# A graph attention layer on one core: the destinations' three-part logits, twelve narrow products or four wider ones

## The chip, the cores and the metric

The kernel runs on one core of a Trainium2 chip. The metric is device time in microseconds for one execution. Of the core's engines four compute here: TensorE (PE), VectorE (DVE), ScalarE (ACT) and GpSimd (POOL); SyncE (SP) issues transfers.

## The reference

3125 nodes with 256 features and 50000 edges, sorted by destination. A layer norm is followed by a graph attention with 4 heads of 64, a linear attention mix, and a gelu feed-forward for the better half of the tokens. The change sits in the graph attention:

```
h = einsum('ni,hio->hno', xn, W)
attn_src = einsum('hno,hod->hn', h, a_src);  attn_dst = einsum('hno,hod->hn', h, a_dst)
e = attn_src[:, src] + attn_dst[:, dst]
e = where(e >= 0, e, 0.2 * e) * edge_weight
e_exp = exp(e - max(e));  alpha = e_exp / (segment_sum(e_exp, dst)[:, dst] + 1e-10)
out = segment_sum(h[:, src] * alpha, dst)
```

## The kernel before

Ahead of the loop (to about 123 us) tokens are normalised and projected in 25 blocks of 128 nodes, rows of 260 numbers (256 of h, 4 of attn_src) are stored to a table in HBM, and the linear mix is multiplied. After the loop (from about 620 us) come the division by the sums, the second layer norm and the feed-forward.

Between them the edges are worked in 98 groups of 512 (`TILES` = 4 columns of 128 edges). The loop body holds 8 groups (`LISTS`); every engine runs its own program over it, in a fixed written order, held together by semaphores:

- POOL (L383) gathers the source rows of a group from the table into `G`, four indirect transfers a group. `G` is a ring of four groups (`RING`): the gathers of group g wait for the messages of group g - 4.
- DVE, in step q: `messages(q)` multiplies gathered rows by the exponentials (L936); `visit` makes the one-hot matrix of destinations (L998, `oh`), then the running maximum of the next group (`group_max`, L930), then adds the sums of the group before to the accumulators (`add_last`, L941). Inside that visit stands `add` of group q + 2 (L911): it waits for the gather and for the expanded destination logits and adds the two into `et`. Then come leak (L915), weight (L919), the maximum of the group (L923, `rm`) and `columns(q + 3)`, which compares destinations with the 128 nodes of a block (L870, and L882 for each further block) into `ohT`.
- PE, in step q: `sums(q)` multiplies one-hot by messages, the first of four tiles, then `spread` (L479, the running maximum to all partitions), then the other three (L483); `turn(q + 2)` transposes the maxima (L472); `expand(q + 3)` brings the destinations' logits to the edges: a product with zeros clears the place in PSUM (L460), and `add_dst` (L452) adds products for each block that the group touches.
- ACT takes the spread maximum (L666, L667) and makes the two sets of exponentials (L671, L672) for which the next messages wait; then the factors by which older sums are rescaled (L645 to L658).

The destinations' logits are held as three bf16 parts (`ad3`, 128 x 25 blocks x 3 parts x 4 heads) whose sum is the float32 value. `add_dst` multiplies each part apart and lets PSUM add the parts, since all three products go to the same 4 columns.

Of the kernel before, what the change touches and what calls it, by code (L numbers as in the profile page):

```python
# [6 lines left out]
P = 128  # L7
# [4 lines left out]
ALU = mybir.AluOpType  # L12
ACT = mybir.ActivationFunctionType
AX = mybir.AxisListType
# [5 lines left out]
TILES = 4  # L20
RING = 4
# [4 lines left out]
def gps_layer(nc, x_in, src_in, dst_in, ew_in, gw_in, gas_in, gad_in, wqkv_in, wout_in, bout_in,  # L26
# [22 lines left out]
    HF = HEADS * OUT_F  # L49
    ROW = HF + HEADS  # L50
# [6 lines left out]
    GE = TILES * P  # L57
# [16 lines left out]
    with ExitStack() as ctx:  # L74
        def sb(name, shape, dt=F32):
            return ctx.enter_context(nc.sbuf_tensor(name, shape, dt))

        def sem(name):
            return ctx.enter_context(nc.semaphore(name))

        ps = ctx.enter_context(nc.psum_tensor("ps", [P, 8, 512], F32))
# [32 lines left out]
        zrow = sb("zrow", [1, 2 * P], BF16)  # L114
        ad3 = sb("ad3", [P, NB, 3, HEADS], BF16)
# [15 lines left out]
        G = sb("G", [P, RING, TILES, ROW])  # L131
# [6 lines left out]
        ohT = sb("ohT", [P, 2, GE], BF16)  # L138
# [35 lines left out]
        S = {}  # L174
        for name in ("constants_ready y_weighted gelu_table masks_ready k_padding_zero wqkv_loaded "
                     "block_iota_ready kmax_of_batch sp_go gp_go dve_go act_go deviation_ready b_out_loaded "
                     "w_loaded late_weights_loaded a_loaded w_times_a w_a_ready stats_ready mean_var_ready "
                     "rstd_ready xn_ready xn_turned xnT_ready h_projected rows_staged attn_dst_v_taken "
                     "kq_projected kq_taken b_out_added dst_loaded table_steps tables_stored ranges_loaded "
                     "last_dst_loaded padding_loaded attn_dst_split kmax_steps k_exp ksum_steps ek_turned "  # L180
                     "ek_taken context_summed context_taken c2_multiplied c2_taken mix_multiplied mix_added "
                     "edge_max logit_sum logit_leaky logit_weighted max_turned running_max max_spread "
                     "max_copied exp_ready messages_ready columns_last columns_block attn_dst_last "
                     "attn_dst_block onehot_last onehot_block summed_last summed_block added_last added_block "
                     "added_first sums_split factor_last factor_block factor_first max_kept_first "
                     "max_kept_last max_kept_block final_factors denominator_steps x1_steps weight_ready "
                     "weights_turned weights_taken weights_stored weights_spread counted rank_steps xn2_added "
                     "xn2_ready xn2_turned xn2T_ready hidden_ready gelu_ready y_ready y_taken out_staged "
                     "split_steps acc_zeroed iota_taken").split():
            S[name] = sem("s_" + name)  # L190
# [43 lines left out]
        def blocks_of(eng, regs, slot):  # L234
            return tuple(eng.snap(r, min_val=0, max_val=NB - 1) for r in regs[slot])
# [99 lines left out]
        def _(gp):  # L335
# [13 lines left out]
            gp.memset(ctxT[:, :], 0.0).then_inc(S["constants_ready"], 1)  # L349
            gp.memset(acc[:, :, :], 0.0).then_inc(S["acc_zeroed"], 1)  # L350

            for name, c in dict(attn_dst_last=1, logit_sum=1, logit_leaky=1, logit_weighted=1, edge_max=1, max_turned=2, running_max=2,
                                exp_ready=3, max_spread=3, max_copied=3, messages_ready=3, onehot_last=3, summed_last=4, factor_last=4,
                                max_kept_last=4, added_last=5, columns_block=1, attn_dst_block=1, onehot_block=1, summed_block=1,
                                added_block=1, factor_block=1, max_kept_block=1, added_first=1, factor_first=1, max_kept_first=1,
                                sums_split=2).items():
                gp.sem_inc(S[name], c)
# [44 lines left out]
        def _(pe):  # L402
# [24 lines left out]
            for t in range(NB):  # L427
# [3 lines left out]
                for kc in range(KC):  # L431
                    m = pe.transpose(ps[:, t % 2, kc * P:(kc + 1) * P], xn[:, t % BODY, kc * P:(kc + 1) * P], ident[:, :])
# [14 lines left out]

            def add_dst(p, b, columns):

                for k in range(TILES):  # L450
                    for j in range(3):
                        m = pe.matmul(ps[:, p, 4 * k:4 * k + 4], ohT[:, columns, k:GE:TILES], ad3[:, bass.ds(b, 1), j, :].rearrange("p a h -> p (a h)"),  # L452
                                      start=False, stop=False, skip_group_check=True)
                return m

            def expand(q, ready):

                first, _, last = blocks_of(pe, regs, q)
                p = q % 2
                pe.matmul(ps[:, p, 0:16], zrow[:, 0:P], zrow[:, 0:16], start=True, stop=False, skip_group_check=True)  # L460
                with pe.If(first < last):
                    with pe.Fori(first, last) as b:
                        pe.reg_add(expanded, expanded, 1)
                        pe.wait_ge(S["columns_block"], expanded)
                        add_dst(p, b, 1).then_inc(S["attn_dst_block"], 1)
                pe.wait_ge(S["columns_last"], ready)
                add_dst(p, last, 0).then_inc(S["attn_dst_last"], 1)
# [18 lines left out]
            def sums(q, between):  # L486

                _, start, last = blocks_of(pe, regs, q)
                p = q % 2
                pe.wait_ge(S["messages_ready"], n)  # L490
                pe.wait_ge(S["added_last"], n)
                with pe.If(start < last):
                    with pe.Fori(start, last) as b:
                        pe.wait_ge(S["added_block"], visited)
                        pe.reg_add(visited, visited, 1)
                        pe.wait_ge(S["onehot_block"], visited)
                        add_messages(p).then_inc(S["summed_block"], 1)
                pe.wait_ge(S["added_block"], visited)
                pe.wait_ge(S["onehot_last"], n)
                add_messages(p, [0])  # L500
                between()
                add_messages(p, range(1, TILES)).then_inc(S["summed_last"], 1)

            load_ranges(pe, regs, cursor, 0)
            load_ranges(pe, regs, cursor, 2)
            expand(0, 1)

            for t in range(NB + 2):
# [15 lines left out]
            spread(0, 3)  # L524
            turn(1, 3)
            expand(2, 3)
            pe.wait_ge(S["context_taken"], MIX_HEADS)
            pe.wait_ge(S["late_weights_loaded"], 16 * 9)
# [208 lines left out]
        def _(dve):  # L737
# [38 lines left out]
            for s in range(2):  # L776
                m = dve.tensor_reduce(wbig[:, :, HF + s * HEADS:HF + (s + 1) * HEADS], aprod[:, s, :, :].rearrange("p c (h o) -> p c h o", h=HEADS), AX.X, ALU.add)
# [18 lines left out]
            for t in range(NB):  # L796
                i, j = t // BODY, t % BODY
# [99 lines left out]
            def logits(q, ready, g=None):  # L897


                p = q % 2  # L900
                e = et[:, p, 0:16]
                e16 = e.rearrange("p (k h) -> p k h", k=TILES)

                def add():
                    if q % RING == 0:
                        dve.reg_add(rows, rows, 16 * TILES)
                    dve.wait_ge(s_g[q % RING], rows)
                    if g == NG - 1:
                        dve.wait_ge(S["padding_loaded"], 48)
                    dve.wait_ge(S["attn_dst_last"], ready)  # L910
                    dve.tensor_tensor(e16, ps[:, p, 0:16].rearrange("p (k h) -> p k h", k=TILES), G[:, q % RING, :, HF:ROW], ALU.add).then_inc(S["logit_sum"], 1)  # L911

                def leak():
                    dve.wait_ge(S["logit_sum"], ready)
                    dve.scalar_tensor_tensor(out=e, in0=e, scalar=NEG_SLOPE, in1=e, op0=ALU.mult, op1=ALU.max).then_inc(S["logit_leaky"], 1)  # L915

                def weight():
                    dve.wait_ge(S["logit_leaky"], ready)
                    dve.tensor_tensor(e16, e16, wtr[:, q, :].unsqueeze(2).to_broadcast([P, TILES, HEADS]), ALU.mult).then_inc(S["logit_weighted"], 1)  # L919

                def reduce():
                    dve.wait_ge(S["logit_weighted"], ready)
                    dve.tensor_reduce(rm[:, p:p + 1], e, AX.X, ALU.max).then_inc(S["edge_max"], 1)  # L923
                return add, leak, weight, reduce
# [241 lines left out]
```

## Time and profile before

| | us |
|---|---|
| median of 3 runs | 829.38 (820.99 to 830.68) |
| profiled execution, its own time | 831.26 |
| span of the profiled execution, first to last instruction | 829.2 |
| PE busy in it | 698.8 |
| DVE busy | 594.7 |
| POOL busy | 466.6 |
| ACT busy | 247.1 |

The lines of the profile name the engine, the line of the kernel, the operation, what is written and read (out<-in), and the shapes; times are microseconds unless marked ns. Idle time before an instruction is named after what ended it, where a semaphore tells; "issue" stands for time in which the engine waited for nothing that the profile shows. [...]

### The profile page before, as it was taken

Reading aid. Unit: us, or ns where it says so; the run is one execution under the profiler, and the core shown is the slowest. Engines: PE = TensorE matmul, PEld = TensorE weight load, DVE = VectorE, ACT = ScalarE, POOL = GpSimd, SP = SyncE. Lnnn points to the kernel's source line nnn. Section 1 sums busy time; section 2 is a strip of 40 time slices with the busy share of each in tenths; the row PEclk is TensorE's granted clock in tenths of the full one; section 3 lists DMA queues with packets and bytes.
Section 4 is the critical chain, followed back from the end, with each engine's and each line's share of the span. In section 5 each row is a group of like instructions: output and inputs, shape, how many; then the busy total and the mean of one; then the engine's idle time right before and its main releaser. Section 6 shows DMA issues by size and latency. Waiting matters only on the chain.

```text
span 829.2 us, 18805 instructions
## 1 busy us (share of the span) xinstructions
PE 698.8 (84%) x4369; PEld 537.4 (65%) x4370; DVE 594.7 (72%) x1631; ACT 247.1 (30%) x1013; POOL 466.6 (56%) x512
## 2 busy tenths in 40 slices
PE   3799689877878788879888888789867989999995
PEld 2577566654555565656565656566647879999994
DVE  7665267765767676766676767677769982989895
ACT  1222502222322223322232323233333422333331
POOL 5233437777777777777776777777701260333332
PEclk9999786887887878876586968787878999999998
DMA  6255415655655555655555656566400002000000
GB/s 209 58 184 79 93 53 126 142 137 133 138 131 135 134 135 136 141 128 129 129 133 125 134 135 136 126 137 138 107 21 1 1 2 80 26 33 28 26 26 22
DMA packets 104814, 82.60 MB, mean 100 GB/s; under 512 B 67133, under 2 KB 91566, under 8 KB 104561
## 3 DMA queue, kind: packets, MB, share of 16 engines
q0 software_dynamic: 18816, 52.21, 24.4%
q1 hardware_dynamic: 85873, 29.16, 16.6%
q14 instruction: 100, 0.82, 0.3%
q8 instruction: 25, 0.41, 0.2%
HBM read 74.47 MB, written 6.84 MB: 98 GB/s over the span
## 4 chain that ended last, share of the span: by engine, by line
PE 44%; issue 18%; DVE 18%; DVEq 6%; DMA 4%; ACT 3%; POOL 3%; SPq 2%; ACTq 2%; POOLq 0%
PE ps L483 17%; PE ps L564 8%; PE ps L577 8%; DVE oh L998 4%; PE ps L417 3%; POOL G L383 3%; DVEq L231 3%; PE ps L479 3%; DMA G<-htab,srcr 2%; DVE msg L936 2%; PE ps L423 2%; DVE wprod L1094 1%; DMA x<-in_x 1%; DVE G L1077 1%; ACTq L231 1%
## 5 line engine op out<-in xcount | busy, mean ns | idle before, releaser
L383 POOL DMA_INDIRECT G<-htab,srcr x392 | 372.2, 949 | 158.3 <-issue 133.5
L483 PE MATMUL ps<-msg,oh 128*128 128x260 f32 x784 | 298.6, 518 | 73.8 <-DVE oh L998 73.2
L483 PEld LDWEIGHTS ps<-msg,oh 128*128 128x128 f32 x784 | 174.1, 245 | 103.9 <-issue 78.5
L936 DVE TENSOR_TENSOR msg<-G,ps 128x1024 f32<-128x1024 f32 x98 | 119.2, 1216 | 45.1 <-issue 29.6
L564 PEld LDWEIGHTS ps<-xnT,w 128*128 128x128 f32 x800 | 98.0, 201 | 3.8 <-issue 1.8
L564 PE MATMUL ps<-xnT,w 128*128 128x128 f32 x800 | 98.5, 284 | 2.1 <-ACT wide L727 1.6
L666 ACT ACTIVATE negR<-ps 128x1 f32<-128x1 f32 x98 | 16.8, 171 | 257.8 <-PE ps L479 244.0
L577 PE MATMUL ps<-w,wide 128*128 128x256 f32 x400 | 90.4, 380 | 1.2 <-DVE acc L1101 1.2
L998 DVE TENSOR_TENSOR oh<-ps,dmr 128x512 f32<-128x512 f32 x98 | 67.3, 687 | 21.2 <-issue 19.9
L577 PEld LDWEIGHTS ps<-w,wide 128*128 128x128 f32 x400 | 74.3, 190 | 10.4 <-issue 1.4
L396 POOL TENSOR_SCALAR G<-acc,mw 128x256 f32<-128x256 f32 x25 | 23.1, 923 | 99.4 <-DVE mw L1134 90.2
L452 PE MATMUL ps<-ad,ohT 128*128 x1464 | 72.5, 175 | 5.1 <-DVE ohT L870 1.7
L452 PEld LDWEIGHTS ps<-ad,ohT 128*128 128x128 bf16 x1464 | 63.1, 118 | 9.9 <-issue 6.3
L479 PEld LDWEIGHTS ps<-rg,ones 1*128 1x128 f32 x196 | 34.7, 220 | 41.2 <-issue 41.1
L727 ACT ACTIVATE wide<-ps,b 128x128 f32<-128x128 f32 x200 | 54.2, 389 | 3.5 <-PE ps L564 3.4
L389 POOL TENSOR_TENSOR x<-x,acc 128x256 f32<-128x256 f32 x25 | 22.0, 885 | 54.5 <-DVE acc L1087 54.5
L1129 DVE TENSOR_SCALAR_CACHE_REDUCE kq<-kq,wtok 128x3125 f32<-128x3125 f32 (+24 forms) x25 | 46.6, 1866 | 0.0
L1126 DVE TENSOR_SCALAR_CACHE_REDUCE kq<-kq,wtok 128x128 f32<-128x128 f32 (+23 forms) x24 | 44.9, 1871 | 0.0
L870 DVE TENSOR_SCALAR ohT<-dstb,nodeid 128x512 bf16<-128x512 uint16 x98 | 38.6, 393 | 8.7 <-issue 7.4
L941 DVE SCALAR_TENSOR_TENSOR acc<-acc,fsc,ps 128x260 f32 x74 | 35.2, 475 | 13.2 <-issue 10.3
L417 PE MATMUL ps<-wbig,xnT 128*128 128x392 f32 x100 | 40.1, 526 | 4.3 <-DVE adv L765 4.2
L479 PE MATMUL ps<-rg,ones 1*128 1x1 f32 x196 | 43.1, 287 | 0.0
(139 smaller groups left out, 805.5 us busy)
## 6 DMA issues: line engine op xcount, KB each, us to landing
dstb<-dstu_d SPq DMA_DIRECT2D x98, 128.0 KB
G<-htab,srcr POOLq DMA_INDIRECT x392
htab<-hst SPq DMA_DIRECT2D x25, 130.0 KB, 2.6
out<-G SPq DMA_DIRECT2D x24, 128.0 KB, 1.7
x<-in_x SPq DMA_DIRECT2D x4, 640.0 KB, 8.5
w<-in_L_ffn_w SPq DMA_DIRECT2D x4, 512.0 KB
kq<-w_d SPq DMA_DIRECT2D x1, 1600.0 KB, 6.3
dmr<-dstm_d SPq DMA_DIRECT2D x98, 2.0 KB
```

The costliest lines, as they stand in the source:

```text
L383: gp.indirect_dma_start(G[:, q % RING, k, :], None, htab, bass.IndirectOffsetOnAxis(ap=srcr[:, q, k:k + 1], axis=0)).then_inc(s_g[q % RING ...
L417: m = pe.matmul(ps[:, 2 + b, 0:HW], xnT[:, t % BODY, kc, :], wbig[:, kc, :], start=(kc == 0), stop=(kc == KC - 1))
L452: m = pe.matmul(ps[:, p, 4 * k:4 * k + 4], ohT[:, columns, k:GE:TILES], ad3[:, bass.ds(b, 1), j, :].rearrange("p a h -> p (a h)"), start=F ...
L479: pe.matmul(ps[:, 5, 0:1], ones[:, :], rg[:, q % 2:q % 2 + 1], start=True, stop=True).then_inc(S["max_spread"], 1)
L483: m = pe.matmul(ps[:, 3 + p, 0:ROW], oh[:, p, k, :], msg[:, p, k, :], start=(k == 0), stop=(k == TILES - 1))
L564: m = pe.matmul(ps[:, 2 + half, (c % 4) * P:(c % 4 + 1) * P], w1[:, kc, c * P:(c + 1) * P], xnT[:, t % BODY, kc, :], start=(kc == 0), stop ...
L577: m = pe.matmul(ps[:, 4 + t % 3, 0:D], hT[:, t % 2, c, :], w2[:, c, :], start=(c == 0), stop=(c == FC - 1))
L727: m = act.activation(hT[:, t % 2, c, :], ps[:, 2 + half, (c % 4) * P:(c % 4 + 1) * P], ACT.Gelu_apprx_tanh, bias=b1[:, c:c + 1])
L936: dve.tensor_tensor(msg[:, p, :, 0:HF].rearrange("p k (h o) -> p k h o", h=HEADS), G[:, q % RING, :, 0:HF].rearrange("p k (h o) -> p k h o ...
L998: dve.tensor_tensor(oh[:, q % 2, :, :], iotap.unsqueeze(1).to_broadcast([P, TILES, P]), dmr[:, q, :].unsqueeze(2).to_broadcast([P, TILES, ...
L1126: dve.tensor_scalar(junk[:, 0:lo], wrow[:, 0:lo], wt, 0.0, ALU.is_ge, ALU.add, accum_out=cnt[:, t, 0:1]).then_inc(S["counted"], 1)
L1129: dve.tensor_scalar(junk[:, lo:N], wrow[:, lo:N], wt, 0.0, ALU.is_gt, ALU.add, accum_out=cnt[:, t, 1:2]).then_inc(S["counted"], 1)
```

## The change

The three parts of a block are multiplied side by side: one product with 12 columns for each of the four tiles, in place of three with 4. The place in PSUM that is cleared grows from 16 to 48 columns. VectorE then sums the three parts in a reduction of its own (48 numbers a partition into 16) and adds the gathered source logits to the result, behind a wait on a new semaphore `parts_summed`. The semaphore's start value is set beside the others (two lines, not shown).

```diff
@@ -447,17 +447,17 @@
 
             def add_dst(p, b, columns):
 
+
                 for k in range(TILES):
-                    for j in range(3):
-                        m = pe.matmul(ps[:, p, 4 * k:4 * k + 4], ohT[:, columns, k:GE:TILES], ad3[:, bass.ds(b, 1), j, :].rearrange("p a h -> p (a h)"),
-                                      start=False, stop=False, skip_group_check=True)
+                    m = pe.matmul(ps[:, p, 12 * k:12 * k + 12], ohT[:, columns, k:GE:TILES], ad3[:, bass.ds(b, 1), :, :].rearrange("p a j h -> p (a j h)"),
+                                  start=False, stop=False, skip_group_check=True)
                 return m
 
             def expand(q, ready):
 
                 first, _, last = blocks_of(pe, regs, q)
                 p = q % 2
-                pe.matmul(ps[:, p, 0:16], zrow[:, 0:P], zrow[:, 0:16], start=True, stop=False, skip_group_check=True)
+                pe.matmul(ps[:, p, 0:48], zrow[:, 0:P], zrow[:, 0:48], start=True, stop=False, skip_group_check=True)
                 with pe.If(first < last):
                     with pe.Fori(first, last) as b:
                         pe.reg_add(expanded, expanded, 1)
@@ -908,7 +908,9 @@
                     if g == NG - 1:
                         dve.wait_ge(S["padding_loaded"], 48)
                     dve.wait_ge(S["attn_dst_last"], ready)
-                    dve.tensor_tensor(e16, ps[:, p, 0:16].rearrange("p (k h) -> p k h", k=TILES), G[:, q % RING, :, HF:ROW], ALU.add).then_inc(S["logit_sum"], 1)
+                    dve.tensor_reduce(e16, ps[:, p, 0:48].rearrange("p (k j h) -> p k h j", k=TILES, j=3), AX.X, ALU.add).then_inc(S["parts_summed"], 1)
+                    dve.wait_ge(S["parts_summed"], ready)
+                    dve.tensor_tensor(e16, e16, G[:, q % RING, :, HF:ROW], ALU.add).then_inc(S["logit_sum"], 1)
 
                 def leak():
                     dve.wait_ge(S["logit_sum"], ready)
```

On PE, where the loop's `expand` stands, after the transposition of the maxima. `ps` is PSUM, `ohT` the compared destinations, and the rows from the first branch on are the products of a block that is not the group's last. Before:

```order
L472 MATMUL ps<-ident,rm 1x128 [waits s_edge_max]
L460 MATMUL ps<-zrow 128x16
L461 COMPARE_AND_BRANCH
L462 UNCONDITIONAL_BRANCH
L462 ISA
L452 ISA [waits s_columns_block]
L452 MATMUL ps<-ad,ohT 128x4
L452 ISA
L452 MATMUL ps<-ad,ohT 128x4
L452 ISA
L452 MATMUL ps<-ad,ohT 128x4 x10
```

and with the change, to the same place:

```order
L472 MATMUL ps<-ident,rm 1x128 [waits s_edge_max]
L460 MATMUL ps<-zrow 128x48
L461 COMPARE_AND_BRANCH
L462 UNCONDITIONAL_BRANCH
L462 ISA
L452 ISA [waits s_columns_block]
L452 MATMUL ps<-ad,ohT 128x12 x4
```

Twelve products and two register instructions among them have become four products; nothing else of PE's program stands elsewhere.

On VectorE, from the one-hot of a group that stays in one block to the maximum of the group two ahead. `gathered2` tells of a landed gather, `oh` is the one-hot, `et` holds the logits, `rm` their maximum. Before:

```order
L998 TENSOR_TENSOR oh<-ps,dmr 128x512
L930 TENSOR_SCALAR rj,rg<-ps,rg 1x128 [waits s_max_turned]
L911 TENSOR_TENSOR et<-ps,G 128x16 [waits s_attn_dst_last,gathered2]
L996 UNCONDITIONAL_BRANCH
L915 SCALAR_TENSOR_TENSOR et<-et 128x16 [waits s_logit_sum]
L876 COMPARE_AND_BRANCH [waits s_list3,s_attn_dst_last]
L919 TENSOR_TENSOR et<-et,wtr 128x16 [waits s_logit_leaky]
L923 TENSOR_REDUCE rm<-et 128x1 [waits s_logit_weighted]
```

and with the change (later lines have moved down by two):

```order
L1000 TENSOR_TENSOR oh<-ps,dmr 128x512
L932 TENSOR_SCALAR rj,rg<-ps,rg 1x128 [waits s_max_turned]
L911 TENSOR_REDUCE et<-ps 128x16 [waits s_attn_dst_last,gathered2]
L913 TENSOR_TENSOR et<-et,G 128x16 [waits s_parts_summed]
L998 UNCONDITIONAL_BRANCH
L917 SCALAR_TENSOR_TENSOR et<-et 128x16 [waits s_logit_sum]
L876 COMPARE_AND_BRANCH [waits s_list3,s_attn_dst_last]
L921 TENSOR_TENSOR et<-et,wtr 128x16 [waits s_logit_leaky]
L925 TENSOR_REDUCE rm<-et 128x1 [waits s_logit_weighted]
```

One instruction has been added in front of the addition, and both waits of the addition now stand in front of the reduction.

## Rows read from the trace of the kernel before

**Rows 1.** The page: span; engines' busy time, share, instructions; clock in 40 slices:

```profile
span 829.2 us, 18805 instructions
PE 698.8 (84%) x4369; PEld 537.4 (65%) x4370; DVE 594.7 (72%) x1631; ACT 247.1 (30%) x1013; POOL 466.6 (56%) x512
PEclk9999786887887878876586968787878999999998
```

**Rows 2.** Groups by line, 125 to 603.1 us: busy, mean, idle before, releasers:

```profile
L383 POOL DMA_INDIRECT G<-htab,srcr x376 | 356.8, 949 | 133.8 <-issue 109.0 <-DVE msg L936 24.8
```

**Rows 3.** Gathers on POOL in time: start, us, instruction, idle before:

```profile
125.13 0.94 POOL L383 DMA_INDIRECT G<-htab,srcr  x1 [12.75 <-DVE msg L936]
...
376.40 0.95 POOL L383 DMA_INDIRECT G<-htab,srcr  x1 [0.30 <-issue]
379.19 0.94 POOL L383 DMA_INDIRECT G<-htab,srcr  x1 [1.84 <-issue]
...
450.92 0.94 POOL L383 DMA_INDIRECT G<-htab,srcr  x1 [1.91 <-DVE msg L936]
...
602.07 0.95 POOL L383 DMA_INDIRECT G<-htab,srcr  x1 [0.30 <-issue]
```

**Rows 4.** Waits, 124 to 604 us: who for whom, us, times, longest:

```profile
PE ps L483 <- DVE oh L998: 70.2, 56, 3.9
...
DVE msg L936 <- issue: 29.6, 10, 3.6
...
POOL G L383 <- DVE msg L936: 24.8, 30, 12.7
...
DVE msg L936 <- ACT ps L672: 13.0, 33, 1.3
...
DVE et L911 <- DMA G<-htab,srcr: 5.0, 6, 2.1
```

**Rows 5.** One group in time, VectorE and PE, where PE comes last:

```profile
384.57 0.68 DVE L998 TENSOR_TENSOR oh<-ps,dmr 128x512 f32<-128x512 f32 x1
...
388.74 1.22 DVE L936 TENSOR_TENSOR msg<-G,ps 128x1024 f32<-128x1024 f32 x1 [0.66 <-ACT ps L672]
...
385.73 0.56 PE L452 MATMUL ps<-ad,ohT 128*128 x12
386.15 1.21 PE L483 MATMUL ps<-msg,oh 128*128 128x260 f32 x2
387.29 0.58 PE L479 MATMUL ps<-rg,ones 1*128 1x1 f32 x2
```

**Rows 6.** Another group in time, VectorE, where VectorE comes last:

```profile
330.86 0.17 DVE L911 TENSOR_TENSOR et<-ps,G 128x16 f32<-128x16 f32 x1
331.06 0.18 DVE L915 SCALAR_TENSOR_TENSOR et<-et 128x16 f32<-128x16 f32 x1
...
332.42 0.33 DVE L870 TENSOR_SCALAR ohT<-dstb,nodeid 128x512 bf16<-128x512 uint16 x1
332.68 1.21 DVE L936 TENSOR_TENSOR msg<-G,ps 128x1024 f32<-128x1024 f32 x1
```

**Rows 7.** Groups by line, whole span, shapes apart:

```profile
L452 PE MATMUL ps<-ad,ohT 128*128 x1464 | 72.5, 175 | 5.1 <-DVE ohT L870 1.7 <-DVE ohT L882 1.7 <-issue 1.5
...
L460 PE MATMUL ps<-zrow 1*128 1x16 bf16 x98 | 17.8, 182 | 6.7 <-issue 6.7
...
L911 DVE TENSOR_TENSOR et<-ps,G 128x16 f32<-128x16 f32 x98 | 16.1, 164 | 13.0 <-DMA G<-htab,srcr 12.9
...
L923 DVE TENSOR_REDUCE rm<-et 128x1 f32<-128x16 f32 x98 | 15.9, 162 | 0.9
...
L835 DVE TENSOR_REDUCE kmaxs<-kq 128x1 f32<-128x640 f32 x4 | 3.3, 820 | 1.2 <-ACT kq L604 1.2
```

**Rows 8.** Two stretches: us, each engine's busy time, clock, DMA share:

```profile
244.00:364.00 120.00, 99.91 (x636) 69.11 (x636) 84.65 (x249) 34.28 (x162) 90.17 (x96) 0.80 0.57 135
364.00:484.00 120.00, 104.33 (x636) 71.22 (x636) 85.78 (x247) 36.28 (x166) 87.78 (x93) 0.72 0.58 131
```

More of the change, by code:

```diff
@@ L181, in gps_layer @@
                      "ek_taken context_summed context_taken c2_multiplied c2_taken mix_multiplied mix_added "
-                     "edge_max logit_sum logit_leaky logit_weighted max_turned running_max max_spread "
+                     "edge_max parts_summed logit_sum logit_leaky logit_weighted max_turned running_max max_spread "
                      "max_copied exp_ready messages_ready columns_last columns_block attn_dst_last "
@@ L350, in _ @@
             gp.memset(acc[:, :, :], 0.0).then_inc(S["acc_zeroed"], 1)
-            for name, c in dict(attn_dst_last=1, logit_sum=1, logit_leaky=1, logit_weighted=1, edge_max=1, max_turned=2, running_max=2,
+            for name, c in dict(attn_dst_last=1, parts_summed=1, logit_sum=1, logit_leaky=1, logit_weighted=1, edge_max=1, max_turned=2, running_max=2,
                                 exp_ready=3, max_spread=3, max_copied=3, messages_ready=3, onehot_last=3, summed_last=4, factor_last=4,
```

## The prediction

> **What bounds the kernel now.** I read the page first, then the gathers on POOL, then who waits for whom in the loop over groups, and last two single groups in order of time. The page gives one core, a span of 829.2 us, PE busy for 84% of it, VectorE 72%, and a granted clock that is near full before and after the loop and wavers within it [rows 1]. The share of PE tempts one to call the kernel bound by PE. The loop says otherwise.
>
> From 125.1 to 603.1 us POOL issues 376 gathers, four for each of 94 groups, at 949 ns each [rows 2], one every 1.25 us: 0.95 of work and 0.30 of issue [rows 3]. That pace alone is 376 x 1.249 = 469.6 us. The stretch really takes 356.8 + 133.8 less the 12.75 before the first gather, 477.9 us [rows 2, 3]. The 8.3 us between the two are: waits for a freed slot, that is for messages of four groups earlier, 24.8 - 12.75 - 29 x 0.30 = 3.4 us [rows 4]; the rest, about 5 us, is issue time over the usual 0.30, as the 1.84 us at 379.19 [rows 3]. So POOL paces the loop to within 2%, and nothing in the diff touches a gather.
>
> Beside it runs a second cycle of nearly the same length: messages on VectorE, one-hot, the first tile of sums on PE, the spread maximum, two exponentials on ScalarE, the next messages. VectorE waits for a gather to land only 6 times (5.0 us), and POOL for messages little more [rows 4]: the two cycles are matched within a few microseconds in 478, with a ring of four groups between them. Within the second cycle the lead changes. Of the 94 groups, messages wait for ScalarE's exponentials in 33 (13.0 us, 0.39 each) and 10 times for VectorE's own next code (29.6 us, some 3 us each, where the loop jumps back); in the other 51 VectorE itself comes last. PE waits for the one-hot in 56, so in 38 PE comes last [rows 4].
>
> **The change part by part.**
>
> *Products.* An expansion's twelve products take 0.56 us [rows 5] and one takes 0.175 [rows 7], so they follow each other at (0.56 - 0.175)/11 = 0.035 us. They have 4 columns; the zeroing product has 16 and takes 182 ns against 175 [rows 7], 7 ns for 12 columns, so 12 columns in place of 4 cost about 5 ns. Four products then take 0.175 + 3 x 0.035 = 0.28 us and each expansion saves 0.28 (if the pitch grew with the columns to twice itself, it would still save 0.17). There are 1464/12 = 122 expansions [rows 7]: 34 us of PE time.
>
> *Zeroing.* 32 more columns, by the same 7 ns for 12, cost 19 ns in each of 98: 1.8 us of PE time, less than a tenth of the saving.
>
> *The new reduction.* The trace of before has no reduction of 48 elements into 16. From below: 162 ns for 16 elements into 1. From above the slope to the 640-element one, (820 - 162)/624 = 1.05 ns an element [rows 7], gives 162 + 32 x 1.05 = 196 ns; twice the slope, for the strided read, 230. It reads PSUM as the addition does now at 164 ns [rows 7], so PSUM adds nothing that I can see. The add then waits for it; such a dependent pair starts 0.20 apart at 0.17 of work [rows 6], so 0.03 for the wait. That makes 0.19 to 0.26; I take 0.24 us, 98 times, 23.5 us of VectorE time. The addition stays, with SBUF in place of PSUM; I cost that at nothing, the rows of small operations being all 0.16 to 0.18.
>
> [...]
>
> *Where the 0.24 lands.* Queued behind it on VectorE are the leak, weight, maximum and columns of the group two and three ahead, and then the messages of the next group. Where VectorE is last, the next messages are 0.24 later, as at 332.42 to 332.68, where they follow the columns with no pause [rows 6]. Where VectorE pauses for its code, the pause starts later too. That is (51 + 10) x 0.24 = 14.6 us on the second cycle. In the 33 groups that wait 0.39 on average the pause covers it.
>
> *Where the 0.28 lands.* At 385.25 the one-hot is done and PE begins sums only at 386.15, behind the products; the messages then wait 0.66 for ScalarE [rows 5]. There 0.28 is gained. It counts where PE is last (38) and ScalarE is last afterwards (33). If the two were independent, 38 x 33/94 = 13 groups, 3.7 us; at most 33 x 0.28 = 9.2. I take 5. In the other groups PE only waits longer for the one-hot.
>
> *Sum.* The second cycle gets 14.6 - 5 = 9.6 us longer (5.4 to 14.6). The 5.0 us in which VectorE waits for gathers swallow that much; the remainder delays the freed slots and so the gathers: +4.6, of which the ring takes a little. I take +4 us, 831.3 + 4 = 835 in the profiled execution's terms. That execution (831.26) lies 1.9 above the median of 829.38, so the forecast is **833 us**. The work ahead of the loop has three expansions and two additions, of opposite sign and 0.3 us each at most; after the loop nothing changes.
>
> **The rivals.**
>
> *PE's saving shows.* For it: 34 us of PE time saved against 23.5 added on VectorE, and PE is last in 38 groups. If the whole cycle got shorter, POOL would still take 469.6 + 5 us: only the 3.4 us of its waits can go, and a little around the loop. 831.3 - 4.5 - 1.9 = 825 us.
>
> *VectorE becomes the bound* (the other side). If every one of the 98 additions delays the next messages, because pauses of VectorE stand where the delay has already been passed on, 23.5 less the 5.0 that gather waits absorb, 18.5 us, go through: 848 us, slower by 2.2%. It decides once VectorE's waits for ScalarE (13.0 us) are gone. Against it: 33 pauses of 0.39 are larger than 0.24.
>
> [...]
>
> **How the numbers follow.** Forecast 0.64 (its own range 827 to 841), PE's saving 0.18, VectorE bound 0.10, clock 0.08. The range: from 822, the 825 less the scatter of the three times shown (821.0 to 830.7 round 829.4), to 846, which leaves out the upper half of the two slow cases. Over 2%, 16.6 us, is about what a measurement here tells from no change. Faster by that needs 813, below POOL's pace with everything else as it is: 0.03. Slower needs 846: most of VectorE bound, half of the clock, 0.12. Same: 0.85.
>
> **What would show it.** The reduction should stand at 0.19 to 0.23 us, four products at about 0.28. POOL's gathers should still come every 1.25 us, with its waits for messages up from 3.4 us by some 4. VectorE's waits for ScalarE should shrink from 13.0 us and PE's waits for the one-hot grow from 70.2. The forecast is wrong if the gathers themselves get shorter or longer, if the mean clock in the loop moves by more than 0.05, or if the pauses of 3 us at the loop's jump change.

## The result, and the profile after

The changed kernel takes 858.78 us (median of 4 runs, 854.35 to 861.27) against 829.17 for the kernel before (4 runs, 820.99 to 830.68): a ratio of 1.0364, 95% interval 1.0318 to 1.0410. The forecast was 833, with a range up to 846, and 0.12 for slower by over 2%. It was wrong: the kernel is slower by 3.6%, beyond the range.

The profiled execution took 854.35 us, the lowest of the four, so the trace shows 23.1 us of the 29.6 by which the medians differ; the other 6.5 no kept trace shows. First the page, to be laid beside [rows 1]; the last line is the queue q14, read as the one that brings VectorE its instructions (packets, MB), since edits of VectorE's program alone take it to 110 packets (f2) and to 83 (g1):

```profile
span 852.5 us, 16708 instructions
PE 659.8 (77%) x3393; PEld 494.7 (58%) x3394; DVE 611.4 (72%) x1729; ACT 246.9 (29%) x1013; POOL 466.9 (55%) x512
PEclk9899879787869787668887776776788999999998
q14 instruction: 111, 0.90, 0.3%
```

PE is busy 39 us less, VectorE 17 us more, POOL the same. Of before, the same queue moved:

```profile
q14 instruction: 100, 0.82, 0.3%
```

The rows of the touched lines, by line and shape, whole span (count, busy us, mean ns), to be laid beside [rows 7]:

```profile
L452 PE MATMUL ps<-ad,ohT 128*128 x488 | 35.0, 181 | 7.3 <-issue 2.4 <-DVE ohT L882 2.0 <-DVE ohT L870 1.7
...
L460 PE MATMUL ps<-zrow 1*128 1x48 bf16 x98 | 19.6, 200 | 6.5 <-issue 6.5
...
L911 DVE TENSOR_REDUCE et<-ps 128x16 f32<-128x48 f32 x98 | 19.2, 196 | 17.5 <-DMA G<-htab,srcr 17.3
...
L913 DVE TENSOR_TENSOR et<-et,G 128x16 f32<-128x16 f32 x98 | 17.4, 177 | 3.4
```

These are as forecast. The loop is not. POOL's gathers (124 to 630 us) and the waits of the same stretch, to be laid beside [rows 2, 4]:

```profile
L383 POOL DMA_INDIRECT G<-htab,srcr x376 | 357.1, 950 | 158.9 <-issue 106.2 <-DVE msg L938 52.7
```

```profile
PE ps L483 <- DVE oh L1000: 123.4, 73, 7.1
...
POOL G L383 <- DVE msg L938: 52.7, 46, 13.6
...
DVE msg L938 <- issue: 35.1, 10, 4.2
DVE oh L1000 <- issue: 32.9, 33, 1.7
...
DVE msg L938 <- ACT ps L672: 8.0, 17, 0.7
...
DVE et L911 <- DMA G<-htab,srcr: 6.0, 8, 1.8
```

A gather still takes 0.95 us. The stretch from the first gather to the last was 477.9 us and is now 357.1 + 158.9 - 13.6 = 502.4: 24.5 more, all of it POOL waiting for messages, 52.7 us in place of 24.8. Who made the messages late? VectorE's waits for ScalarE fell from 13.0 to 8.0. What grew are the two rows named "issue", in which VectorE waits for nothing that a semaphore shows: messages 29.6 to 35.1, one-hots 19.9 to 32.9, together 18.5 us. In time they look like this. VectorE of before at one of the jumps back (start, duration, instruction, idle before it), then after:

```profile
283.51 1.22 DVE L936 TENSOR_TENSOR msg<-G,ps 128x1024 f32<-128x1024 f32 x1 [2.92 <-issue]
284.65 0.69 DVE L998 TENSOR_TENSOR oh<-ps,dmr 128x512 f32<-128x512 f32 x1
```

```profile
286.44 0.54 DVE L870 TENSOR_SCALAR ohT<-dstb,nodeid 128x512 bf16<-128x512 uint16 x1
291.06 1.22 DVE L938 TENSOR_TENSOR msg<-G,ps 128x1024 f32<-128x1024 f32 x1 [4.08 <-issue]
293.85 0.69 DVE L1000 TENSOR_TENSOR oh<-ps,dmr 128x512 f32<-128x512 f32 x1 [1.57 <-issue]
```

Before, the one-hot followed the messages without a pause, 1.14 us from start to start. Now there is a **second pause** of 1.57 us between them, and the first one is 4.08 in place of 2.92. The jump comes nine times. Over the nine, messages to one-hot is 2.5 to 3.0 us everywhere and was 1.14 everywhere; the first pause averages 3.85 (34.7/9) and was 3.27. What it does to PE and to POOL, in the same places:

```profile
294.68 1.21 PE L483 MATMUL ps<-msg,oh 128*128 128x260 f32 x2 [7.13 <-DVE oh L1000]
```

```profile
293.13 0.94 POOL L383 DMA_INDIRECT G<-htab,srcr  x1 [1.27 <-DVE msg L938]
```

The instruction packets arrive as the pauses do. In the 7 us from the jump to the one-hot (287 to 294) VectorE's queue brought three packets; before, in the 5 us of the same piece (280 to 285), two:

```profile
q14 instruction: 3, 0.02, 1.3%
```

```profile
q14 instruction: 2, 0.02, 1.3%
```

Per pass of the loop it brought eight packets in place of seven, in each of the eight stretches between the nine jumps (one of each, 286 to 327.8 us with the change and 278.5 to 318.6 before):

```profile
q14 instruction: 8, 0.07, 0.5%
```

```profile
q14 instruction: 7, 0.06, 0.5%
```

The addition stands in three branches of a group, so the reduction makes each group of the body three instructions longer and its 8 groups 24. Ahead of the body stand two additions and 8 groups written out, the first of them with two such branches: 2 + 2 + 7 x 3 = 25. So two theories stood against each other.

- **Place**: where VectorE's loop body lies among the packets decides the pauses, whatever the added instructions do.
- **Work**: the reduction itself, on a cycle with no slack, costs the 25 to 30 us (the rival "VectorE becomes the bound").

### The profile page after: what moved, and what is told of

It reads as the page before. It is cut to its first block, busy times and chain, and to the rows that moved or that the text cites. A ratio compares the mean times of both kernels' runs of the same rounds, so it can differ in the third digit from the quotient of the medians.

```text
span 852.5 us, 16708 instructions
## 1 busy us (share of the span) xinstructions
PE 659.8 (77%) x3393; PEld 494.7 (58%) x3394; DVE 611.4 (72%) x1729; ACT 246.9 (29%) x1013; POOL 466.9 (55%) x512
## 3 DMA queue, kind: packets, MB, share of 16 engines
q0 software_dynamic: 18816, 52.21, 23.6%
## 4 chain that ended last, share of the span: by engine, by line
PE 34%; issue 23%; DVE 22%; DVEq 8%; DMA 5%; POOL 3%; SPq 2%; ACT 2%; ACTq 1%; POOLq 0%
PE ps L483 10%; PE ps L564 8%; PE ps L577 7%; DVEq L231 4%; PE ps L417 3%; DVE oh L1000 3%; DMA G<-htab,srcr 3%; POOL G L383 3%; PE ps L423 2%; DVE msg L938 2%; DVE acc L943 2%; PE ps L479 1%; DVE rj L932 1%; DVE wprod L1096 1%; DMA x<-in_x 1%
## 5 line engine op out<-in xcount | busy, mean ns | idle before, releaser
L483 PE MATMUL ps<-msg,oh 128*128 128x260 f32 x784 | 295.2, 513 | 126.0 <-DVE oh L1000 125.6
L938 DVE TENSOR_TENSOR msg<-G,ps 128x1024 f32<-128x1024 f32 x98 | 119.3, 1217 | 44.7 <-issue 35.1
L564 PEld LDWEIGHTS ps<-xnT,w 128*128 128x128 f32 x800 | 95.7, 197 | 4.0 <-issue 2.0
L564 PE MATMUL ps<-xnT,w 128*128 128x128 f32 x800 | 96.2, 280 | 2.3 <-ACT wide L727 1.8
L1000 DVE TENSOR_TENSOR oh<-ps,dmr 128x512 f32<-128x512 f32 x98 | 67.4, 687 | 34.9 <-issue 32.9
L396 POOL TENSOR_SCALAR G<-acc,mw 128x256 f32<-128x256 f32 x25 | 23.1, 924 | 98.3 <-DVE mw L1136 89.1
L479 PEld LDWEIGHTS ps<-rg,ones 1*128 1x128 f32 x196 | 34.7, 220 | 42.6 <-issue 42.5
L921 DVE TENSOR_TENSOR et<-et,wtr 128x16 f32<-128x16 f32 x98 | 17.6, 180 | 33.3 <-DVE et L917 32.4
L365 POOL TENSOR_TENSOR x<-x,boutb 128x256 f32<-128x256 f32 x25 | 18.1, 732 | 41.7 <-DVE xn L757 41.7
L712 ACT ACTIVATE xnT<-ps 128x256 f32<-128x256 f32 x25 | 9.6, 384 | 108.1 <-PE ps L554 108.1
L870 DVE TENSOR_SCALAR ohT<-dstb,nodeid 128x512 bf16<-128x512 uint16 x98 | 36.4, 372 | 6.2 <-issue 5.3
```

What stands on the lines that cost most here:

```text
L479: pe.matmul(ps[:, 5, 0:1], ones[:, :], rg[:, q % 2:q % 2 + 1], start=True, stop=True).then_inc(S["max_spread"], 1)
L483: m = pe.matmul(ps[:, 3 + p, 0:ROW], oh[:, p, k, :], msg[:, p, k, :], start=(k == 0), stop=(k == TILES - 1))
L564: m = pe.matmul(ps[:, 2 + half, (c % 4) * P:(c % 4 + 1) * P], w1[:, kc, c * P:(c + 1) * P], xnT[:, t % BODY, kc, :], start=(kc == 0), stop ...
L870: dve.tensor_scalar(ohT[:, 0, :], dstb[:, q, :], nodeid[:, bass.ds(last, 1)], None, ALU.is_equal).then_inc(S["columns_last"], 1)
L938: dve.tensor_tensor(msg[:, p, :, 0:HF].rearrange("p k (h o) -> p k h o", h=HEADS), G[:, q % RING, :, 0:HF].rearrange("p k (h o) -> p k h o ...
L1000: dve.tensor_tensor(oh[:, q % 2, :, :], iotap.unsqueeze(1).to_broadcast([P, TILES, P]), dmr[:, q, :].unsqueeze(2).to_broadcast([P, TILES, ...
```

## The experiments

Each was timed in three rounds (g2 in five) against the kernel before on the same chip. A ratio compares with the times of before from that chip; the first row has the median from the result. Pauses are the two rows "issue" of the waits, messages and one-hots; POOL's waits are those for messages.

| kernel | median us | ratio (95%) | pauses, us | POOL's waits, us |
|---|---|---|---|---|
| before | 829.2 | 1 | 29.6 + 19.9 | 24.8 |
| the change | 858.8 | 1.0364 (1.0318 to 1.0410) | 35.1 + 32.9 | 52.7 |
| e1: before, body 25 later | 848.2 | 1.0242 (1.0213 to 1.0272) | 29.0 + 37.3 | 42.7 |
| f1: before, body 153 later | 848.5 | 1.0229 (1.0186 to 1.0272) | 29.4 + 37.0 | 38.6 |
| f2: before, laid out as the change | 854.4 | 1.0287 (1.0217 to 1.0357) | 35.7 + 32.6 | 49.9 |
| h1: before, end alone 24 later | 826.7 | 0.9992 (0.9951 to 1.0032) | 29.0 + 20.4 | 19.9 |
| e2: change, body 128 later than before's | 829.4 | 1.0003 (0.9969 to 1.0036) | 28.5 + 19.2 | 22.5 |
| f4: change, body 110 later | 831.7 | 1.0042 (1.0016 to 1.0068) | 28.5 + 19.6 | 23.1 |
| e3: reduction alone, laid out as the change | 859.2 | 1.0400 (1.0331 to 1.0469) | 36.0 + 31.9 | 53.6 |
| f3: the same, body 128 later | 832.9 | 1.0055 (1.0021 to 1.0090) | 28.3 + 19.8 | 27.7 |
| e4: products alone | 824.4 | 0.9959 (0.9928 to 0.9991) | 29.6 + 19.2 | 22.5 |
| g1: before, VectorE's loop written out | 822.7 | 0.9921 (0.9895 to 0.9947) | 0.4 + 19.1 | 22.0 |
| g2: change, VectorE's loop written out | 823.3 | 0.9934 (0.9909 to 0.9959) | 0.3 + 18.9 | 23.6 |
| g3: change, half the jumps | 829.9 | 1.0012 (0.9986 to 1.0038) | 13.1 + 25.2 | 28.6 |

### The place without the change, and the change without the place

The first pair keeps one and drops the other. e1 is the kernel before with 25 instructions on VectorE ahead of the loop; each counts up a semaphore for which nobody waits any more, and they run once.

```diff
+            for _ in range(25):
+                dve.sem_inc(S["dve_go"], 1)
             for operation in logits(0, 2):
```

> The kernel before, with 25 instructions that only count a semaphore added to VectorE's program at a place ahead of the loop where it waits 6.0 us for the first gather. Nothing is computed differently; VectorE's loop code starts 25 instructions later in its program, as it does with the change (its end then 25 later, where the change has 49). Theory A (placement: the longer pauses after the jump back, 29.6 + 19.9 us of idle before messages and one-hot in the trace of before against 35.1 + 32.9 after, come from where the loop's code lies): the two rows rise to about 35 + 33 us and the time to 842 to 850 us. Theory B (the reduction itself lengthens VectorE's cycle, and the pauses only show it): 829 us, both rows as before. Theory C (placement, but the loop's length counts and not its start): 829 us too, and only kernels with the longer loop show the pauses.

e2 is the change with 103 such instructions at that place, so that the body begins 128 later than in the kernel before, at the same place if what counts repeats every 128, which was my assumption.

```diff
+            for _ in range(103):
+                dve.sem_inc(S["dve_go"], 1)
             for operation in logits(0, 2):
```

> The changed kernel, with 103 such counting instructions ahead of the loop: its loop's code starts 128 instructions later than in the kernel before. [...] Theory A: the idle time before messages and one-hot falls back to about 30 + 20 us and the time to 838 to 845 us. Theory B: 858 us as without them. Theory C: 858 us.

25 instructions that compute nothing made the kernel before slower by 2.4%, and 103 such took the whole loss of the change away. Neither went quite as expected: in e1 only the second pause came, the first stayed at 29.0 us in all, and e2 lies some 9 us below the 838 to 845 that theory A gave it. VectorE at a jump, of e1 and of e2:

```profile
247.44 1.22 DVE L936 TENSOR_TENSOR msg<-G,ps 128x1024 f32<-128x1024 f32 x1 [3.36 <-issue]
249.85 0.69 DVE L998 TENSOR_TENSOR oh<-ps,dmr 128x512 f32<-128x512 f32 x1 [1.19 <-issue]
```

```profile
282.98 1.22 DVE L938 TENSOR_TENSOR msg<-G,ps 128x1024 f32<-128x1024 f32 x1 [3.15 <-issue]
284.12 0.68 DVE L1000 TENSOR_TENSOR oh<-ps,dmr 128x512 f32<-128x512 f32 x1
```

The second pause stands in the first and not in the second. The waits of e2 (124 to 605 us) are those of before again:

```profile
DVE msg L938 <- issue: 28.5, 9, 3.7
POOL G L383 <- DVE msg L938: 22.5, 28, 10.6
DVE oh L1000 <- issue: 19.2, 32, 1.1
DVE msg L938 <- ACT ps L672: 5.3, 12, 0.7
```

### Does it repeat, and how near is the edge?

f1 is e1 with 153 instructions in place of 25, 128 more. f4 is e2 with 85 in place of 103, so that the body begins 110 later than before's, 18 ahead of e2's place.

> The kernel before with 153 = 25 + 128 counting instructions ahead of VectorE's loop. If code comes in packets of 128 instructions, only the start's place in a packet counts, and this one has the same place as the kernel shifted by 25: second pause of 1.3 to 1.8 us between messages and one-hot after every jump back, idle before one-hot 33 to 38 us, 846 to 852 us (the 153 instructions themselves take some 7 us in a place where 6 were idle). If the distance itself or the length of the program counts, the second pause is absent or of another size, and the time nearer 830.

> [...] Theory A: no second pause, 827 to 832 us; it can't gain much over the shift by 103 (829.4), where there is no second pause either. If the second pause comes by chance of the transfers and not by place: anything up to 858.

f1 costs what e1 costs within the noise (1.0229 and 1.0242), with the same second pause, and e2's 128 cost nothing (1.0003): in these runs the place counts as if modulo 128 instructions (or a divisor of it). The 153 instructions took longer than the 7 us expected: ahead of the addition that follows them VectorE's idle time is 14.4 us in f1 (0.09 each), 9.8 with e2's 103, and 6.00 in before, for the gather. That it is not merely the number of instructions ahead of the loop follows too: 25 and 153 are slow, 103 and 85 on top of the change's own 25 are not. f4 stands beside e2 (the intervals overlap) and has no second pause. So, counted modulo 128, a body that begins 18 earlier than before's has no second pause (f4, 1.0042 with the change's work in it), and somewhere between 0 and 25 later the second pause sets in.

### Which part of the place

f2 gives the kernel before both ends of the changed body: 25 instructions ahead, as e1, and 24 that are never executed, 3 in each step's branch that is not taken. h1 has those 24 alone.

```diff
                 with dve.If(start < last):
+                    if g is None:
+                        for _ in range(3):
+                            dve.sem_inc(S["dve_go"], 1)
                     if g != 0:
```

> The kernel before with VectorE's loop laid out as in the changed kernel: 25 counting instructions ahead of the loop and 24 more inside it, three a group in a branch that no group takes here. Start and end of the loop's code then lie where the change puts them, and nothing more runs in the loop. Theory A (place of start and of end): the pauses of the change, about 35 + 33 us, a packet more a pass (8 in place of 7), and 852 to 858 us; what the change has above it is the reduction less PE's saving, 0 to 6 us. If the end's place does not count: 848 us as with the start alone moved. If both were wrong: 829.

> The kernel before, with 24 instructions on VectorE that are never executed inside the loop's body (3 in each of 8 untaken branches) and nothing ahead of the loop: its code starts where it did and ends 24 instructions later. With 25 more ahead of it this was 854.4 us; those 25 alone were 848.2. If the place at which the body starts decides the second pause, messages to one-hot stays at 1.14 us at the passes' starts and the time is 829 to 837, up to 7 us for a longer first pause. If the length of the body decides it, the second pause of some 1.6 us stands there and the time is 846 to 855.

f2, which computes in the old way, shows the change's pauses nearly to the figure (its waits, 124 to 632 us):

```profile
POOL G L383 <- DVE msg L936: 49.9, 45, 12.3
DVE msg L936 <- issue: 35.7, 10, 4.2
DVE oh L1001 <- issue: 32.6, 33, 1.8
```

and h1 shows those of before (VectorE at a jump):

```profile
281.74 1.22 DVE L936 TENSOR_TENSOR msg<-G,ps 128x1024 f32<-128x1024 f32 x1 [2.95 <-issue]
282.87 0.68 DVE L1001 TENSOR_TENSOR oh<-ps,dmr 128x512 f32<-128x512 f32 x1
```

A longer body alone costs nothing (h1 lies even below the 829 to 837 expected); the place of its beginning costs 2.4% (e1), by the second pause; both together also lengthen the first pause (29.0 us to 35.7) and bring the eighth packet a pass (8 in f2 from 287 to 329.6 us, 7 in e1 from 242.4 to 287 and in h1 from 276.7 to 317.5; 110 packets in all, 111 in the change, 101 in e1 and h1). Of the 3.6%, 2.9% (2.2 to 3.6) come without one instruction of the change being executed.

### What the parts cost by themselves

e3 adds VectorE's part alone: the reduction runs, into a place that nobody reads, and the products and the addition stay as they were (the cleared place has 48 columns, as in the change). f3 is e3 with 103 instructions ahead, as e2. e4 has PE's part alone. The cut of e3, with the slices shortened to "...":

```diff
+                    dve.tensor_reduce(spare[:, p, :]..., ps[:, p, 0:48]..., AX.X, ALU.add).then_inc(S["parts_summed"], 1)
+                    dve.wait_ge(S["parts_summed"], ready)
                     dve.tensor_tensor(e16, ps[:, p, 0:16]..., G[...], ALU.add).then_inc(S["logit_sum"], 1)
```

> VectorE's part alone: twelve products and the addition as before, and ahead of the addition a reduction of the same 48 numbers into a tile that nobody reads, with the same wait behind it (32 of the 48 columns are zero; the place that is cleared is 48 columns wide). VectorE's program has the same length and places as with the change. Theory A: as the change, 858 to 862 us, the pauses at 35 + 33 us. Theory B: 858 to 862 us too, but without a jump in the pauses being needed for it. If PE's part of the change was what cost the time, this stays at 830 to 835.

> [...] Theory A: no second pause, and the reduction's own price shows: 829 + 3 to 7 = 832 to 836 us. If the reduction itself were worth its full 98 x 0.24: 848 to 852.

> PE's part alone: four products of 12 columns, and the addition takes only the first of the three parts (the other two parts are left out of the logits); no reduction, VectorE's program as long as before. Theory A and B: 822 to 829 us, pauses as before, since PE saves 0.28 us an expansion and gathers set the pace of the loop. If PE's shorter work lowers the granted clock and that costs the time, 840 or more and a mean clock in the loop below 0.75.

By e3 alone one would have taken the reduction for guilty: it alone makes the whole loss, and the products alone a small gain, just what the theory of the work says. f3 undoes that. The same 98 reductions, with the body elsewhere, cost 0.55% (0.21 to 0.90), 4.6 us of 829; the products give back 0.41% (0.09 to 0.72), 3.4 us; both in e2 come out at 0.03% (-0.31 to 0.36).

### Without the jump

g1 and g2 write VectorE's ten passes out, before and with the change, so that VectorE never jumps back; the other engines keep their loops. g3 is the change with two passes in one body, so that every second jump is gone.

```diff
-            groups(step)(dve)
+            for q in range(LISTS):
+                step(q, q)
+            for _ in range(LOOPS - 2):
+                for q in range(LISTS):
+                    step(None, q)
+            for g in range((LOOPS - 1) * LISTS, NG):
+                step(g, g % LISTS)
```

> The kernel before with VectorE's loop written out: the ten passes of eight groups stand one behind the other, without a jump back; the other engines keep their loops. Theory A (pauses come from the jump back): no pause of 3 us ahead of messages any more. The gathers then set the pace alone, 1.25 us each: the 3.4 us in which POOL waits for messages go, 822 to 826 us. If written-out code is fetched too slowly, pauses appear all over and the time rises over 829.

> The changed kernel with VectorE's loop written out in the same way. Theory A: no pauses, the change costs next to nothing on the pace of the gathers: 822 to 828 us, faster than the kernel before. If the reduction cost the 30 us by itself: 850 or more.

> The changed kernel with 16 groups in a pass of VectorE's loop in place of 8, five passes in place of ten; the loop starts at the same place as in the changed kernel. Theory A: half as many jumps, so half of the roughly 30 us that the change costs: 838 to 846 us, with four or five double pauses left. If the pauses come with the groups and not with the jumps: 858.

g1 and g2 are faster than before by 0.8% and 0.7%, and their intervals overlap: without the jump the change is neither a loss nor a gain that shows. The waits of g1 (124 to 604 us):

```profile
DVE et L911 <- DMA G<-htab,srcr: 33.2, 47, 2.1
POOL G L383 <- DVE msg L936: 22.0, 31, 12.9
DVE oh L998 <- issue: 19.1, 35, 0.7
...
DVE msg L936 <- issue: 0.4, 2, 0.2
```

The pauses ahead of messages are gone (0.4 us of 29.6), and VectorE now waits 33.2 us for gathers to land where it waited 5.0. That is what the prediction's two cycles "matched within a few microseconds" stood on, seen directly: without pauses VectorE's cycle is some 33 us shorter than POOL's, and before's pauses filled 28 of them. So taking these pauses away gained only 0.8%, while 18.8 us more of them (f2) cost 2.9%, some 24 us: little was left to take them, and VectorE's waits for ScalarE grew beside them, from 13.0 us to 18.7 between first and last gather.

g3 keeps four of the nine jumps, with both pauses at each (first pauses 2.9 to 3.7 us, messages to one-hot 2.4 to 3.2), and costs 0.1% (-0.1 to 0.4), far less than the 838 to 846 us expected. Its pauses are 38.3 us in all, fewer than the 49.5 of before; that expectation took half of the change's loss, as if before's pauses had no slack to fall into. That the ring of four groups fills again in a pass without a jump may add to it; no run shows that.

## Why the prediction was wrong

**The bound: right.** POOL's gathers stayed at 0.95 us, and the longer stretch is POOL waiting for messages (24.8 us before, 52.7 with the change). g1 shows that the second cycle was as near as the prediction read it, and that it was near because of its pauses.

**The durations: right.** The reduction takes 196 ns (0.19 to 0.26 was given, 0.24 taken); at 284.74 and 284.96 of the trace after, reduction and addition start 0.22 apart. The addition itself, costed at nothing, went from 164 to 177 ns. Four products take 0.29 to 0.30 us in a group that touches one block (0.28 forecast), the zeroing 200 ns (201). PE's two touched lines fell by 35.7 us together (34 less 1.8 forecast).

**Where the 0.24 and the 0.28 land: right in sign, the first too large.** For the reduction alone its terms give 9.6 us, the 14.6 on VectorE less the 5.0 of gather waits; f3 measured 4.6 (1.7 to 7.5). For the products alone PE's saving could show up to 4.5; e4 measured 3.4 (0.7 to 6.0). The sum, +4, was 0.2 (-2.6 to 3.0) in e2. As forecast, the reduction went into VectorE's waits for ScalarE first: 13.0 us before, 3.6 in f3. Only about half of the rest came through. Between first and last gather VectorE had 22.7 us more to do in f3 than before (18.7 of work, 4.0 of gaps too short for a row of their own) and waited 19.0 less: 9.4 of that in the messages' waits for ScalarE, the rest spread over other waits that shrank by 1 to 3 us each, which the forecast did not count.

**The step that failed** is the sentence "where VectorE pauses for its code, the pause starts later too". It costed the added instruction as time to run and took the pauses at the jump as fixed (it counted ten; nine stand at jumps, the tenth is one of 0.2 us). But their length belongs to the place of the code, and 49 added instructions moved that: the beginning of the body by 25, its end by 49. The pauses grew by 18.5 us, and f2, which moves the code alone, is slower by 2.9%. The prediction had the row of these pauses in hand [rows 4], named a change of them as what would make it wrong, and had no case, no price and no chance for it. The range, 846 at its top, was built from rivals that all ran over the work of the instructions or the clock. In hindsight, a case "the pauses change" with bounds from the rows of before would have been: from nothing, if the jump lands as well as it did, to one more pause of up to 3 us at each of nine jumps, 27 us. The forecast of 833 had already spent the 5.0 us of gather waits, so the case reaches up to 860.

**The rivals.** *PE's saving shows* gave 825; that is about e4's time (824.4), where the reduction is absent. *VectorE becomes the bound* gave 848, as near to the result as any case came, by a mechanism that is not the one: its own mark was VectorE's waits for ScalarE used up, and they stand at 8.0 us, while the reduction alone costs 4.6. *The clock* has 0.08 of the chances and is one of the range's two slow cases (half of it counts in the 0.12 for slower); that PE's longer idle time lowers the granted clock, no run shows. Its price was an estimate from [rows 8], where 0.08 of clock goes with 3 gathers of 1.25 us in 120 us: 15 us over four such stretches, 844 to 848. PE's waits for the one-hot grew from 70.2 to 123.4 us, and the clock did not move in the profiled execution: in the two stretches of [rows 8] it read 0.80 and 0.72 of full before and 0.78 and 0.78 with the change, and over the span 0.841 and 0.844. In the change's other three executions, 3.3 to 6.9 us longer, it was 0.823 to 0.837 over the span; what it cost there stays open.

**What fits less well.** Of the 24.5 us by which the stretch grew, 18.5 are pauses and e2 allows 1.9 for the change itself (its stretch is 357.3 + 133.1 - 10.6 = 479.8); some 4 us are left. VectorE's account between first and last gather says where they lie. In e2 it had 20.7 us more to do than before and its waits fell by 18.8. With the change it had 21.3 us more to do, but its waits other than the pauses fell by only 15.2. Why they gave less beside longer pauses is not shown. And the change's 3.64% stands 0.8 points above f2's 2.87%, where e2's 0.03% leaves nothing to add; the intervals overlap, the stretches of the two kept traces are only 1.0 us apart (502.4 and 501.4), and the runs don't settle it.

## What to carry to other kernels

Where an engine's program loops and the row "issue" ahead of the first instruction of its body is large and comes once a pass, that pause is a cost of its own, and here it depended on where the code lies: 25 instructions ahead of the loop brought a second one, and 24 in the body besides lengthened the first. So give a change of it a case with a price and a chance. When a small edit costs far more than its work, move the code without the edit, and run the edit with the code moved, before blaming the work; an experiment with one part alone (e3 here) moves the code as well and can mislead. If the engine that loops is near the bound, try its passes written out, or half the jumps; here either took back the change's 3.6% (g2 and g3, 0.9934 and 1.0012).

## What the runs showed of the hardware that I had not expected

25 instructions on VectorE that are executed once, ahead of the loop, cost the kernel before 2.42% (2.13 to 2.72), about 20 us, and 153 cost 2.29% (1.86 to 2.72), about 19. With 24 that are never executed besides the 25 it was 2.87% (2.17 to 3.57), about 24 us; the 24 alone made no difference (0.9992, 0.9951 to 1.0032). 103 ahead of the changed loop gave its whole loss back (1.0364 and 1.0003).

At the nine jumps back VectorE stands idle for 2.81 to 3.60 us in the kernel before (29.4 us, 3.27 on average) and for 3.41 to 4.19 in the change. The change, e1, e3, f1, f2 and g3 have a second pause, always in the same place, between the messages and the one-hot of the body's first group: 2.37 to 3.18 us from start to start, where the others have 1.13 to 1.14, so 1.2 to 2.0 us more. The kernels written out have none of the first: 0.4 and 0.3 us in all (g1 and g2).

That VectorE waits for its code in these pauses is my reading of the packets' arrivals. Over the span of before, q14 moved 0.82 MB in 100 packets, 8.2 kB each. At the nine jumps of the change a packet starts 0.6 to 1.1 us after the messages, and the one-hot 1.8 to 2.0 us after that packet; in the lines shown the packet starts at 292.04 and the one-hot at 293.85. Before, a packet starts 0.6 to 1.1 us after the messages too (at 284.14 in the lines shown), but there the one-hot starts 1.14 after the messages, 0.1 to 0.5 us behind the packet (at 284.65). No trace names the packet of an instruction: that the one-hot's code lies in that packet where there is a second pause, and in an earlier one where there is none, is not shown. Nor is how far behind the beginning of before's body the second pause sets in; the runs have 0 and 25.
